# Weighted-sum bursts of an attention stream in every second iteration instead of four in a row

**Trace summary.** The page is one execution under the profiler, slowest core; times in us unless marked ns, Lnnn a source line. Parts: engine busy times, 40 slices in busy tenths (PEclk is TensorE's granted clock), DMA queues, the critical chain, the costliest instruction groups (busy, mean ns, idle before and its releaser), DMA issues.

```text
span 531.1 us, 8364 instructions; the slowest of 8 cores (522.3 to 531.1 us)
## 1 busy us (share of the span) xinstructions
PE 463.9 (87%) x2962; PEld 363.2 (68%) x2962; DVE 371.6 (70%) x852; ACT 302.7 (57%) x621; POOL 116.3 (22%) x105
## 2 busy tenths in 40 slices
PE   7758949998879999999899798999887979999990
PEld 6645626565768876889768465656576867899870
DVE  2649846787558765678967987578755885459786
ACT  4148846987264334647465798688744422745552
POOL 1002101002185540100306600000219840001101
PEclk9869987999999999999979999799999999999996
DMA  8889897984700010005457178280420000000002
GB/s 232 232 249 275 220 224 198 239 207 129 236 0 2 11 50 0 1 2 150 155 151 229 50 198 184 84 211 1 116 104 1 1 0 1 0 2 1 0 1 79
DMA packets 31352, 56.12 MB, mean 106 GB/s; under 512 B 2176, under 2 KB 12416, under 8 KB 31232
## 3 DMA queue, kind: packets, MB, share of 16 engines
q1 hardware_dynamic: 31312, 55.60, 38.8%
HBM read 44.06 MB, written 15.73 MB: 113 GB/s over the span
## 4 chain that ended last, share of the span: by engine, by line
PE 63%; DVE 18%; issue 6%; DMA 6%; ACT 4%; POOL 1%; SPq 1%; POOLq 0%; DVEq 0%; ACTq 0%
PE bank L765 10%; PE bank L903 9%; PE bank L742 8%; PE bank L892 6%; PE bank L935 6%; PE bank L721 5%; DMA stk<-qk_parts 3%; PE bank L706 3%; PE bank L823 3%; PE bank L724 3%; DVE stats L1317 3%; PE bank L665 2%; DVE xn L1333 2%; DVE masked L1505 2%; PE bank L787 2%
## 5 line engine op out<-in xcount | busy, mean ns | idle before, releaser
L1505 DVE CUSTOM_DVE_ANT_0 masked<-bank,mask 128x512 f32<-128x512 f32 x128 | 85.5, 686 | 47.8 <-PE bank L892 46.3
L1157 ACT ACTIVATE probs<-masked,nmax 128x512 f32<-128x512 f32 x128 | 91.5, 716 | 27.5 <-DVE nmax L1505 27.5
L903 PE MATMUL bank<-ident,probs 128*128 128x128 f32 x512 | 82.0, 285 | 5.8 <-ACT probs L1157 3.2
L892 PE MATMUL bank<-stk 128*128 128x512 f32 x128 | 63.9, 503 | 20.7 <-issue 11.9
L903 PEld LDWEIGHTS bank<-ident,probs 128*128 128x128 f32 x512 | 62.8, 146 | 26.7 <-issue 15.0
L1676 POOL TENSOR_SCALAR ve<-mv 128x4 f32<-128x4 f32 x20 | 4.8, 242 | 275.5 <-DVE mv L1320 275.5
L1394 DVE TENSOR_TENSOR hid_lo<-hid_z_cat,hid_hi 128x512 fp32r<-128x512 f32 x48 | 37.8, 791 | 36.2 <-ACT hid_z_cat L1067 28.0
L1149 ACT ACTIVATE pT<-bank 128x512 f32<-128x512 f32 x80 | 46.8, 585 | 20.7 <-PE bank L903 19.6
L892 PEld LDWEIGHTS bank<-stk 128*128 128x128 f32 x128 | 25.5, 201 | 44.3 <-issue 29.6
L935 PE MATMUL bank<-pT,vn 128*32 128x256 f32 x512 | 41.0, 398 | 2.7 <-DVE ag L1543 2.7
L1059 ACT ACTIVATE hid_hi<-hid_z_cat,vectors 128x512 fp32r<-128x512 f32 x32 | 23.2, 724 | 32.7 <-PE bank L765 31.6
(11 more groups left out here) (166 smaller groups left out, 1084.9 us busy)
## 6 DMA issues: line engine op xcount, KB each, us to landing
stk<-qk_parts SPq DMA_DIRECT2D x64, 256.0 KB, 6.3
qk_parts<-pT SPq DMA_DIRECT2D x8, 512.0 KB, 4.8
adjT_raw<-in_adj_turned SPq DMA_DIRECT2D x4, 1024.0 KB, 10.1
qk_parts<-xn SPq DMA_DIRECT2D x8, 512.0 KB, 9.4
v_lo<-whole_V SPq DMA_DIRECT2D x4, 1024.0 KB, 10.6
probs<-in_adj SPq DMA_DIRECT2D x2, 1024.0 KB, 11.8
pT<-in_adj SPq DMA_DIRECT2D x2, 1024.0 KB, 12.8
res<-in_x SPq DMA_DIRECT2D x4, 512.0 KB, 10.5
```

The lines of the kernel that those rows point to most:

```text
L892: pe.matmul(banks[4 + i % SCORE_BANKS][:, :], STK[s][:, 0, j, b * P:(b + 1) * P], STK[s][:, 1, j, :], start=True, stop=True).then_inc(*pe_ ...
L903: last = pe.transpose(bank[:, k * P:(k + 1) * P], PR[:, t % PROBS, k * P:(k + 1) * P], ident[:, :])
L1157: act.activation(PR[:, i % PROBS, :], SM[:, i % MASKED, :], ACT.Exp, scale=-1.0, bias=NMAX[:, i % MASKED:i % MASKED + 1], accum_out=RS[:, ...
L1505: dve.tensor_tensor_reduce(SM[:, i % MASKED, :], banks[4 + i % SCORE_BANKS][:, :], MASK[s][:, b, :], -float(HD) ** -0.5, 3.0e38, ALU.add, ...
```

**Timings so far.**

| what | us |
|---|---|
| median of 3 runs | 530.76 (530.73 to 531.4) |
| span of the profiled execution, slowest core (its own time) | 531.1 |
| spans of the 8 cores | 522.3 to 531.1 |
| TensorE busy | 463.9 (87%) |
| VectorE busy | 371.6 (70%) |
| ScalarE busy | 302.7 (57%) |
| GpSimd busy | 116.3 (22%) |

**Computes.**

```python
q, k, v = split_heads(x @ Wq + bq), split_heads(x @ Wk + bk), split_heads(x @ Wv + bv)
scores = einsum('bhqd,bhkd->bhqk', q, k) / sqrt(32)
scores = where(adj > 0, scores, NEG)
attn = softmax(scores)
out = einsum('bhqk,bhkd->bhqd', attn, v)      # the weighted sums
x = layernorm(x + out @ Wo + bo)
# layers 1 to 3: adjacency sums and two-layer networks, then softplus of a normalised-Laplacian layer
```

**Patch.** The bursts of sets 0 to 6 are issued at offsets 12, 14, 16 and 18 from the set's first tile instead of 13, 14, 15 and 16. The product in VectorE moves from offset 18 to 19. The last set keeps its four bursts in iterations 68 to 71 and its product in iteration 72. The instructions and their number stay.

```diff
@@ def outputs_at(i):
     for p in range(SETS):
-        if 0 <= (k := i - SET_TILES * p - (13 if p < SETS - 1 else 12)) < NB:
+        every = 2 if p < SETS - 1 else 1
+        k, r = divmod(i - SET_TILES * p - 12, every)
+        if r == 0 and 0 <= k < NB:
             return p, k
     return None
@@ def attn_at(i):
-    return SETS - 1 if i == STREAM - 1 else p if (p := set_at(i, 18)) != SETS - 1 else None
+    return SETS - 1 if i == STREAM - 1 else p if (p := set_at(i, 19)) != SETS - 1 else None
```

**Predicted.** The prediction took TensorE to pace the attention stream. New waits of +1.2 us, removed idle of -0.8 us and +0.6 us at the stream ends gave 530.8 + 1.0 = 531.8 us, range 528.0 to 534.8.

**Outcome.** The kernel now needs 0.98% more time.

| what | us |
|---|---|
| changed kernel, median of 4 runs | 536.05 |
| kernel before, median of 4 runs beside it | 530.95 |
| ratio | 1.0098, 95% interval 1.0065 to 1.013 |
| span of the profiled execution, slowest core (its own time 535.12) | 533.3 |
| mean span of the 8 cores, before and after | 525.8 and 530.7 |

A forecast was written before the change was run, and what follows sets the result against it.

The forecast's parts named there:

- term for the streams' ends: At each stream's end set 6's product falls behind the normalisation; 0.3 us per pair shows, 0.6 us in two.
- 1.63 us of slack: Slack of the neighbour sums at 386.89, set against TensorE's last bursts starting 1.9 us later at a stream's end.
- new wait of a first burst for the product of the set before: Inside the stream, the product is queued one iteration earlier instead of three; 0.3 us of new wait per set.
- 0.8 us of removed idle: After the last segment's start, TensorE's idle on the softmax before first bursts shrinks: 4 x 0.2 = -0.8 us.
- the step that transfers between projection and segment hide such waits: Segments start on scratch transfers, TensorE idling 2.67 us, so gains or waits between a projection and the next segment vanish.
- the four waits behind the last segment's start: Two sets per pair have first bursts there, where no transfer hides anything: 4 x 0.3 = +1.2 us.
- strongest other way: In the stream, alternate bursts let softmax keep up: 0.4 us less in 14 sets, 525.8 us; faster by over 0.2%: 0.25.
- one burst leaves, one enters, 0: One burst leaves before the projection's end, one enters after the last segment's start: +0.57 - 0.57 = 0.

**Why the prediction was wrong.**

The prediction said 531.8 us, a loss of 1.0 us, with a range up to 534.8. Measured were 536.05 us, a loss of 5.1. It had the right way and the right first cause; the step that failed is its term for the streams' ends, 0.3 us per pair, 0.6 us in all. These ends grew by 3.0 us per pair, 6.0 in all, and that is the main cause.

**Main cause: the product of set 6 behind the normalisation at the stream's ends.** The change moves VectorE's product of set 6 from iteration 66 to 67, and the normalisation of the residual is issued in 66. With that product alone put back, the kernel took 530.21 us, 1.0012 of the kernel before. With that product alone made late in the kernel before, it took 537.98 us, 1.0151. The stretch from the residual statistics to the neighbour sums, called an end here, went from 9.2 us to 10.7 to 14.1 us; over both pairs from 18.3 to 24.3 us per core, more than the whole difference in mean core span of the two profiled executions (4.9 us).

**Where the size failed.** The prediction took one end of the kernel before as a fixed schedule: last bursts 1.9 us later, less 1.63 us of slack, 0.3 us per pair. Where the normalisation took 1.38 us, the 1.9 was right (the bursts started 5.15 us after the statistics, 3.17 before), yet the end grew by 1.6 us. Elsewhere it grew by up to 4.9. Two terms were missing, both put at nothing without a reason:

- GpSimd. Its split of W2, one operation of 2.34 us that makes the low part of a weight matrix, comes when a load has landed and `rstd` is done, so on most ends it meets either the normalisation or the subtraction behind it, which makes the low part of xn (the second input of the neighbour sums). In the kernel before both orders gave 9.2 us, since the two run one after the other on VectorE and TensorE waited for neither until both were done. On the core from which the prediction took its durations the split met the second, at both ends. Once TensorE waits for what lies behind the normalisation, a slow one costs it 2.0 us more. Ten of 16 ends had 3.4 to 3.5 us for the normalisation and averaged 13.0 us; the other six averaged 10.7. In the kernel before 11 of 16 had 3.4 to 3.5 us, at no cost. With GpSimd's split moved behind its next `rstd` the normalisation took 1.4 us on all 16 ends of the changed kernel, and they averaged 11.1 us instead of 12.2; the whole took 543.51 us, as the rest of the kernel became 6.6 us longer. The lines of the kernel before, second end of the profiled core:

```profile
383.37 2.34 POOL L1745 TENSOR_TENSOR w_lo<-w_lo,w_hi 128x1024 fp32r<-128x1024 f32 x1 [2.39 <-DMA w_lo<-whole_W]
...
383.52 3.27 DVE L1339 TENSOR_TENSOR stk<-xn,stk 128x1024 fp32r<-128x1024 f32 x1 [1.12 <-ACT stk L1038]
```

- The clock. TensorE's idle grew from 1.35 us to 3.3 or 5.3 us, and the granted clock after it fell from 1.00 to 0.70 and 0.55 on the profiled core. On the worst end of the profiled core: bursts start 4.0 us later, they and the projection take 2.0 and 0.4 us more, 6.4 in all, less 1.7 us of slack, which is the 4.7 us measured (13.89 against 9.21). With the idle filled by dummy transposes the clock stayed at 1.00 and ends with a slow normalisation shrank from 13.0 to 11.1 to 11.2 us.

The two terms account for the whole growth. With the clock held, the stretch from the last bursts to the projection took 2.37 us and from there to the neighbour sums 1.64 us, so with a fast normalisation an end would take 5.15 + 2.37 + 1.64 = 9.2 us (an estimate from these rows), as before the change: by the distance between starts the slack was some 2.0 us, a little more than the 1.63 us of idle that the prediction subtracted, and the 1.6 us that such ends grew is the clock's. Ends with a slow one would take 11.1 to 11.2 us, 2.0 us more. Per end, over all 16, that is 10/16 x 2.0 = 1.2 us for GpSimd and some 1.8 us for the clock, together the 3.0 us measured. In the whole time neither part is shown by itself: the changed kernel with the idle filled took 537.03 us and without the filling, beside it, 537.71, which is inside the scatter.

The Trainium skill, SBUF — State Buffer, section Who interferes with whom, says that VectorE and GpSimd share a pair of SBUF ports under an exclusive lock, so that between two instructions that both need the pair the one that starts first blocks the other for its whole length. The trace agrees: where the split of 2.34 us began 0.06 us earlier, the first of the four instructions of the normalisation took 2.43 us instead of 0.42 us and ended 0.15 us after the split, and the other three took 0.40 us each; and the split took 3.24 us instead of 2.34 us where VectorE's subtraction of 1.23 us had begun 0.20 us earlier. The Trainium skill, TensorE: Matmul & The Clock Gate, section What's actually happening, has TensorE at 1.2 GHz when it has been idle and at 2.4 GHz when busy; the trace agrees, with 1.94 us for the same 16 matmuls that took 1.07 us.

**The waits inside the stream.** The prediction put 0.3 us on each new wait of a first burst for the product of the set before, charged four of them, and took back 0.8 us of removed idle: +0.4 us. The waits are there, 0.34 to 0.57 us, twelve on the profiled core, 5.4 us in all. They cost nothing that can be measured: the kernel with these waits and the product of set 6 put back took 1.0012 of the time before. Taking them away too removed 5.9 us of them per core, raised the waits of the scores by 3.9 us, most of it at the starts of the segments, and gave 1.0031. So the step that transfers between projection and segment hide such waits agrees with the runs. Whether the four waits behind the last segment's start cost the 1.2 us charged for them is too small a question for the whole time, whose intervals are 0.3 to 0.4% wide to either side.

**The gain it was weighed against.** The "strongest other way", 5.6 us less idle by letting the softmax keep up, did not come: neither of the two kernels with spread bursts and a product of set 6 in its old place was faster than the kernel before. With all products in their old places and the bursts spread, the waits of the scores were 12.2 us per core against 9.4 before the change, so idle that the spreading removed came back at the starts of the segments, at least in part. The step "one burst leaves, one enters, 0" was not tested by itself, but the profiled executions agree with it. Summed over both pairs, the first segments took 42.7 us per core in the kernel before and 41.1 in the changed one, and from the start of the last segment to the statistics it was 44.8 and 45.9 us, where two bursts of 0.57 us had entered. From the first scores to the statistics it was 181.1 and 180.3 us, and the kernel with nothing but the late product of set 6 had 180.0: the two ways of placing the bursts can't be told apart.

**What to carry to other kernels.**

When an instruction moves by one slot in an in-order queue, look at the last round, where other stages are interleaved: what lies between the old and the new place there may be a whole stage. Before a slack is subtracted, read the same stretch on all cores and rounds, because equal sums can hide parts that trade places, and a new wait may fall on one part alone. A wait that grows on TensorE can cost more than its length, by a slower clock after it (here 1.6 to 1.9 us per end), and new waits in a stream whose segments start on transfers can cost nothing that is measured (here 5.4 us of them).

**What the runs showed of the hardware.**

- The granted clock stayed at 1.00 after 1.35 us of idle, and it was 0.70 in the 5.7 us after 3.27 us of idle and 0.55 in the 6.6 us after 5.30 us. The idle's length alone does not set this: in the changed kernel with GpSimd's split of W2 moved behind its next `rstd`, the 5.7 us after the same 3.27 us of idle had 0.50 on another core.
- The same normalisation of four instructions took 1.38 us alone, 3.40 us with one large GpSimd operation beside it and 5.49 us with two one after the other. Moving one 2.4 us GpSimd operation to a later place made the rest of the kernel 6.6 us per core longer.
- 36 transposes of 128x128 in fp32 in a row took 4.12 us, 0.11 us each, at a granted clock of 1.00.
